# LayerNorm's normalisation on VectorE: a three-operand instruction with a repeated rstd column in place of a two-scalar one

**Trace summary.** How to read it: one execution, slowest core, us unless ns; L and a number is a source line. 1 busy time by engine, 2 the same in 40 slices (tenths; PEclk the granted TensorE clock), 3 DMA queues, 4 the chain that set the end, 5 groups by cost and what they waited for, 6 DMA issues and landing times.

```text
span 213.3 us, 7026 instructions; the slowest of 8 cores (212.6 to 213.3 us)
## 1 busy us (share of the span) xinstructions
PE 203.3 (95%) x1822; PEld 169.6 (80%) x1822; DVE 157.1 (74%) x434; ACT 126.8 (59%) x304; POOL 105.7 (50%) x170
## 2 busy tenths in 40 slices
PE   5999999998999999999999999999999999999982
PEld 5898898787798867988687897879797797878662
DVE  4778699788899687779675785967776686766453
ACT  5557776556649773675557674846567664745521
POOL 7333414848627761856644355564455643452400
PEclk9999999999999999999999999999999999999998
DMA  4865000006999989688269999466866679360001
GB/s 91 222 202 146 0 0 6 0 0 147 226 224 229 222 186 230 160 206 194 68 144 227 217 217 220 98 168 164 185 151 157 157 172 225 94 148 0 5 9 41
DMA packets 18754, 29.63 MB, mean 139 GB/s; under 512 B 2698, under 2 KB 14492, under 8 KB 18588
## 3 DMA queue, kind: packets, MB, share of 16 engines
q1 hardware_dynamic: 18568, 29.12, 58.7%
q10 hardware_dynamic: 148, 0.07, 0.3%
HBM read 3.49 MB, written 0.52 MB: 19 GB/s over the span
## 4 chain that ended last, share of the span: by engine, by line
PE 81%; DVE 6%; issue 6%; ACT 3%; POOL 2%; DVEq 1%; ACTq 0%; POOLq 0%
PE bank L978 13%; PE bank L937 8%; PE bank L963 8%; PE bank L1021 7%; PE bank L964 7%; PE bank L920 4%; PE bank L996 4%; PE bank L921 3%; PE bank L922 3%; PE bank L949 2%; PE bank L366 2%; PE bank L1039 2%; PE bank L1040 2%; PE bank L551 2%; PE bank L1041 2%
## 5 line engine op out<-in xcount | busy, mean ns | idle before, releaser
L1233 POOL TENSOR_TENSOR key_sums<-w_raw 128x256 f32<-128x256 f32 x62 | 44.8, 733 | 40.8 <-ACT w_raw L1102 40.5
L1154 DVE TENSOR_REDUCE nm<-bank 128x2 fp32r<-128x512 f32 x64 | 44.0, 688 | 19.4 <-PE bank L937 16.6
L1102 ACT ACTIVATE w_raw<-bank 128x512 f32<-128x512 f32 x64 | 37.4, 594 | 30.2 <-PE bank L964 28.8
L963 PE MATMUL bank<-qk_parts 128*128 128x256 f32 x128 | 34.2, 293 | 0.4 <-ACT w_raw L1102 0.2
L1227 POOL TENSOR_TENSOR halves_of<-k_sum,halves_of 128x256 fp32r<-128x256 f32 x32 | 23.3, 733 | 22.1 <-ACT halves_of L1117 21.9
L964 PE MATMUL bank<-qk_parts 128*128 128x256 f32 x128 | 32.7, 281 | 0.0
L978 PE MATMUL bank<-w_raw,v 128*32 128x256 f32 x512 | 31.7, 380 | 0.0
L1110 ACT CAST qk_parts<-bank 1x256 fp32r<-1x256 f32 x64 | 23.3, 363 | 10.9 <-PE bank L949 9.3
L937 PE MATMUL bank<-qk_parts 128*128 128x256 f32 x128 | 28.3, 303 | 0.5 <-DVE nm L1154 0.3
L963 PEld LDWEIGHTS bank<-qk_parts 128*128 128x128 f32 x128 | 24.2, 189 | 3.4 <-issue 3.0
L978 PEld LDWEIGHTS bank<-w_raw,v 128*32 128x32 f32 x512 | 16.6, 110 | 10.3 <-issue 0.2
(11 more groups left out here) (153 smaller groups left out, 417.8 us busy)
## 6 DMA issues: line engine op xcount, KB each, us to landing
qk_parts<-halves_of SPq DMA_DIRECT2D x64, 256.0 KB, 4.2
qk_parts<-halves_of SPq DMA_DIRECT2D x64, 128.0 KB, 3.7
w_raw<-in_L_attn_W_qkv SPq DMA_DIRECT2D x1, 1536.0 KB, 9.8
x<-in_x SPq DMA_DIRECT2D x4, 128.0 KB, 4.1
wout<-in_L_attn_W_out SPq DMA_DIRECT2D x8, 64.0 KB
out<-x SPq DMA_DIRECT2D x4, 128.0 KB, 2.8
w_raw<-in_L_attn_w_qkv SPq DMA_DIRECT2D x1, 192.0 KB, 4.2
pos<-position_table SPq DMA_DIRECT2D x2, 64.0 KB
```

Source lines behind the costliest of these rows:

```text
L963: eng.matmul(out, k_parts[:, par, t.at, keys], q_twice[:, par, t.at, :], start=True, stop=False)
L1102: eng.activation(p1[:, t.exp_at, par, :, :], halves(S_BANK[par], S), ACT.Exp, scale=ATTN1_SCALE).then_inc(q["exp_ready"], 1)
L1154: eng.tensor_reduce(nm1[:, t.slot, :, M_ROW[par]], halves(MAX_BANK, S), AX_X, ALU.max, negate=True).then_inc(q["max_ready"], 1)
L1233: eng.tensor_tensor(key_sums[:, t.n // 2 % 2, 2 * (t.n % 2) + par, :], p1[:, t.exp_at, par, 0, :], p1[:, t.exp_at, par, 1, :], ALU.add).th ...
```

**Old kernel.**

| | before |
|---|---|
| time, median of 3 runs | 215.14 us |
| time of the profiled execution | 215.27 us |
| its span, slowest core | 213.3 us |
| TensorE matmul busy | 203.3 us (95%) |
| VectorE busy | 157.1 us (74%) |
| ScalarE busy | 126.8 us (59%) |
| GpSimd busy | 105.7 us (50%) |
| chain that ended last, TensorE's share | 81% |
| chain that ended last, VectorE's share | 6% |
| chain that ended last, GpSimd's share | 2% |
| normalise instructions (L539) | 32, first at 5.8 us, last at 101.4 us |

**Computes.**

```python
def _layernorm(x, axis=-1, eps=1e-05):
    m = jnp.mean(x, axis=axis, keepdims=True)
    v = jnp.var(x, axis=axis, keepdims=True)
    return (x - m) / jnp.sqrt(v + eps)
...
    x = L0_attn_x
    x = x + 0.5 * _L0_ffn_ref(_layernorm(x, axis=-1), L0_ffn_W_r, L0_ffn_W_k, L0_ffn_W_v, L0_ffn_mu_r, L0_ffn_mu_k)
    x = x + _L0_attn_ref(_layernorm(x, axis=-1), L0_attn_w_qkv, L0_attn_w_proj, L0_attn_b_proj)
    x = x + 0.5 * _L0_ffn_ref(_layernorm(x, axis=-1), L0_ffn_W_r, L0_ffn_W_k, L0_ffn_W_v, L0_ffn_mu_r, L0_ffn_mu_k)
    x = x + 0.5 * _L1_ffn_ref(_layernorm(x, axis=-1), L1_ffn_weight, L1_ffn_alpha, L1_ffn_bias)
    x = x + _L1_attn_ref(_layernorm(x, axis=-1), L1_attn_W_qkv, L1_attn_b_qkv, L1_attn_W_out, L1_attn_b_out)
    x = x + 0.5 * _L1_ffn_ref(_layernorm(x, axis=-1), L1_ffn_weight, L1_ffn_alpha, L1_ffn_bias)
    return x
```

**Change tried.** The 32 normalise instructions keep their inputs, their output and their semaphores. Before, one `tensor_scalar` reads `x` and takes mean and rstd as two per-partition scalars. After, one `scalar_tensor_tensor` reads `x`, takes the mean as scalar, and reads rstd as a second tensor operand, a column of one element for each partition that is repeated over 128 elements by its access pattern.

```diff
         def ln_normalise(dve, q, s):
             dve.wait_ge(q["rstd"], s + 1)
             for j in range(J):
-                dve.tensor_scalar(xn[:, s, j, :], x[:, s, j, :], moments[:, s, j, 0:1], rstd[:, s, j:j + 1],
-                                  ALU.subtract, ALU.mult).then_inc(q["xn_ready"], 1)
+                dve.scalar_tensor_tensor(out=xn[:, s, j, :], in0=x[:, s, j, :], scalar=moments[:, s, j, 0:1],
+                                         in1=rstd[:, s, j:j + 1].to_broadcast([P, C]), op0=ALU.subtract,
+                                         op1=ALU.mult).then_inc(q["xn_ready"], 1)
```

**Effect.** Change in run time: +0.39%.

The kernel with the change took 215.87 us (median of 6 runs, 215.54 to 216.13) against 215.06 us before (6 runs): ratio 1.0039, 95% interval 1.0028 to 1.0050. That is 0.8 us slower, small and clear of noise. A few executions took 230 us or more (one of the six before, 233.12 us); every ratio here leaves them out. The profiled execution took 216.13 us with a span of 213.9 us on its slowest core (before: 215.27 and 213.3 us). TensorE's and VectorE's shares of the span are those of before, 95% and 74%.

What follows compares the result with a forecast made beforehand. The prediction took TensorE to bound the kernel, with 81% of the chain that ended last against VectorE's 6%. It added 0.2 us at most over 32 instructions, nothing on the chain, and forecast 215.2 us, range 214.4 to 216.2.

Steps and rivals of the forecast that it cites:

- Alone, the new form was to cost 0 to 6 ns more: Each of the 32 normalise instructions: old median 344 ns, three-operand form 344 to 350 ns, so 0 to 6 ns longer.
- The stretches beside GpSimd were to stay: Normalise instructions beside GpSimd: same stretches expected, no gain; if they vanished, one or two us less, about 213.5 us.
- The stretches were to stay the same: Stretched normalise instructions: old mean 450 ns against median 344 ns, 3.4 us of VectorE time, expected unchanged in the new form.
- The sum: All 32 normalise instructions together: 0 to 6 ns each, 0.2 us in all at most.
- Few of these instructions were seen on the chain that ended last: Chain in the first half: two normalise instructions at 30.91 us for 0.60 us, one at 48.21 us for 0.26 us.
- a cost on it of 3 x 6 ns: Added time on the chain that ended last, from its three normalise instructions: 3 x 6 ns, taken as nothing.
- The strongest way to a slower kernel: Repeated column read in a second pass: 128 ns each, 4.1 us for 32, 219.2 us at most; slower by over 2%: 0.02.

**Why the prediction was right in its range and too small in its sum.**

The main cause of the measured 0.8 us: the old instruction, one tensor in SBUF and two scalars, streams its columns at 0.55 ns each, the three-operand one at 1.05 ns each. Where the instruction runs alone this is hidden, as the old form has about 60 ns more of fixed cost, and both take about 345 ns on 128 columns. Where it has to wait for a GpSimd instruction on SBUF, the fixed cost passes during the wait and only the stream is left: the instruction ends 84 ns behind the GpSimd instruction in the old form and 149 ns behind it in the new (52 and 82 ns with 64 columns). That makes 47 to 73 ns on each of ten instructions. An eleventh long one, 451 ns before and 449 ns after, shows no difference, and no run says why. Putting the new form into only the seven pairs with such instructions gave 215.74 us against 215.12 us before, and VectorE ended 617 ns late; putting it into only the other nine pairs gave 215.17 us and 25 ns.

- Alone, the new form was to cost 0 to 6 ns more: right. The median went from 344 to 347 ns, and 18 unstretched instructions in the new form cost nothing measurable (ratio 1.0004, interval 0.9994 to 1.0014).
- The stretches beside GpSimd were to stay, since the new form has both tensors in SBUF, so that nothing is gained: right. All of them stayed. In the kernel with the change but without GpSimd's bias additions of block B, three long ones beside them fell from 817, 811 and 615 ns to 351, 345 and 352 ns, and a fourth from 743 to 419 ns, beside another GpSimd instruction. The kernel before has a three-operand instruction of the same size with one operand in PSUM (L769), and it was never stretched: 339 to 352 ns in all 88 cases, over the eight cores, in which a GpSimd instruction was running as it began. The Trainium skill, page "SBUF — State Buffer", section "Who interferes with whom", says that VectorE and GpSimd share one pair of ports, which a `tensor_scalar` in its two-port mode takes, and an instruction with two SBUF inputs too against a GpSimd instruction that reads SBUF. By that rule both forms wait, and the traces agree for the long instructions; beside a GpSimd instruction on only two columns neither form was lengthened (333 to 347 ns).
- The stretches were to stay the same, that is, they had no term in the sum: this is the step that failed. The sum had 0.2 us at most, for 32 instructions of 6 ns. The missing term is the longer stay inside a stretched instruction. It measures 69 + 66 + 47 + 68 ns in four long instructions up to 40 us and 66 + 48 + 69 + 51 + 73 ns in five up to 77 us, 557 ns together. Over these nine VectorE's delay against the kernel before grew from 63 to 617 ns, and VectorE ended 577 ns late. The error behind it was to take equal durations alone for equal streams. One size can't tell a fixed cost from a cost by column; the two forms on only 64 of the 128 columns did at once (309 against 280 ns). The Trainium skill, page "VectorE: DVE Perf Modes", section "The perf-mode tier table", puts fp32 `tensor_scalar` in SBUF at twice the rate of `tensor_tensor`. The 0.55 and 1.05 ns for a column agree, with `scalar_tensor_tensor` behaving as `tensor_tensor` does.
- Few of these instructions were seen on the chain that ended last, and a cost on it of 3 x 6 ns was put at nothing: wrong as a reading. VectorE ended 577 ns late, the span is 0.6 us longer and the time 0.8 us. The chain of the kernel before also has a short piece that a list of its longest ones leaves out:

```profile
47.70 0.13 DVE xn L539
```

  And a chain names less than is on the path. At 33.45 us, where the second and third of the nine long instructions stand (the two tiles of sequence 3 in block B), the chain after the change reads:

```profile
33.31 0.82 POOL x L545
34.14 0.03 issue
34.16 0.02 DVEq L738
34.18 0.01 issue
34.20 0.09 DVE xn L539
34.29 0.64 issue
34.93 0.41 DVE x L739
```

  The 0.64 us put down to "issue" is the time in which VectorE is still inside the second stretched instruction (33.45 to 35.00 us for the two) with the update of `x` (L739) next in its queue. The instruction is on the path though the chain names its line for 0.09 us.
- The strongest way to a slower kernel was to be a second pass over a repeated column, 219.2 us at the most: that mechanism is not there. A full tile of ones in place of the column gave the same durations (346 and 864 ns against 347 and 870) and 216.20 us against 215.12 us before.

The predicted 215.2 us was 0.7 us under the measured 215.87 us, within the range of 214.4 to 216.2 us. The range held by its width: it had no term for what happened. The traces explain 0.58 us, at the lower end of the 0.6 to 1.1 us that the interval of the ratio gives; whether the other 0.2 us is noise stays open.

**What to carry to other kernels.**

Two forms of an instruction that take the same time alone need not cost the same: compare them at two sizes, to part the fixed cost from the cost by column, and look at them where they wait for another engine, where only one of the two may show. When a group's mean lies far above its median, price a change on the stretched instructions by themselves, since here nearly all of the lost time came from them (617 ns of delay with the new form in these alone, 25 ns with it in all the others). An "issue" piece in a chain can be an instruction that is still running on that engine; look at what the engine does in it before calling the instruction off the path.

**What the runs showed of the hardware that was not expected.**

- On 64 columns the three-operand form is the shorter one, 280 against 309 ns, though it reads two tensors: the old form has about 60 ns more of fixed cost, and the slower rate costs the new one only 32 ns on 64 columns. The second per-partition scalar seems to be what costs it: a `tensor_scalar` of 128x128 with one such scalar takes 286 ns in the kernel before, against 344 ns with two.

```profile
L733 DVE TENSOR_SCALAR work<-wT,rden x8: 286/286/289, 23.5 to 43.2; 128x128 f32<-128x128 f32 x8
```

- The wait goes both ways. With GpSimd's bias additions of block B left out, its power instruction (L534, 707 ns in the median) took 1.18 us beside VectorE's `w_lo` subtraction, which reads two SBUF tensors:

```profile
32.42 0.68 DVE L488 TENSOR_TENSOR w_lo<-w_raw,w_hi 128x512 fp32r<-128x512 f32 x1
32.48 1.18 POOL L534 TENSOR_TENSOR rstd<-var_eps,minus_half 128x2 f32<-128x2 f32 x1 [0.50 <-POOL var_eps L532]
```

- Not every GpSimd instruction holds VectorE up. In the kernel before, over its eight cores, 24 normalise instructions began beside one on two columns (L532, L534) and took 333 to 344 ns, as if alone.
- Where two stretched instructions follow each other, the forms differ less in the second: 47 to 51 ns on 128 columns (764 and 811 ns in sequence 3 of block B), and not at all on 64 (766 and 763 ns). The traces show that GpSimd's second instruction beside them takes 724 to 726 ns (medians over the cores) in the old form, 771 to 777 ns in the new one, and 721 to 727 ns in the new one on 64 columns. So the longer stream seems to hold GpSimd up in its turn, and the second normalise instruction ends as much later.
